# Projecting queries and keys two quads ahead in a gated cross-attention block

### Which function is being tuned?

```python
def xattn(query, key, value, mask, Wq, bq, Wk, bk, Wv, bv):
    Q = (query @ Wq.T + bq).reshape(B, Sq, H, hd).transpose(0, 2, 1, 3)
    K = (key @ Wk.T + bk).reshape(B, Skv, H, hd).transpose(0, 2, 1, 3)
    V = (value @ Wv.T + bv).reshape(B, Skv, H, hd).transpose(0, 2, 1, 3)
    scores = jnp.einsum('bhqd,bhkd->bhqk', Q, K) / scale
    scores = jnp.where(mask == 0, -jnp.inf, scores)
    attn = jax.nn.softmax(scores, axis=-1)
    return jnp.einsum('bhqk,bhkd->bhqd', attn, V).transpose(0, 2, 1, 3).reshape(B, Sq, H * hd)

def ffn(x, w_up, w_down):                # ternary weights, RMS-normalised input of each layer
    h = jax.nn.gelu(ternary_linear(x, w_up), approximate=False)
    return ternary_linear(h, w_down)

x = x + jnp.tanh(g_xattn[0]) * xattn(layernorm(x), ctx, ctx, mask, Wq, bq, Wk, bk, Wv, bv)
x = x + jnp.tanh(g_ffn[0]) * ffn(layernorm(x), w_up, w_down)
```

### What was edited?

The task that is done in each batch moves: a quad's Q and K are projected in the last two batches of the second quad before it (Q is copied out of PSUM in the first batch of the quad before it), and K of the second quad is projected before the loop. SyncE issues a quad's query transfers first, then loads x and the context (the context now three quads ahead), then the key transfers of the second quad. The two mask transfers become one, from a two-row copy of the mask. VectorE's layer norm runs its statistics in the last batch, their aggregation in the first and the normalisation in the second, instead of in batches 0, 1 and 2.

```diff
@@ -67,7 +67,7 @@
         exp_bias_quad = [sb(f"exp_bias_quad{p}", [KV, NB]) for p in range(2)]
         mask_all = sb("mask_all", [QUADS, NB * KV], I32)
         masked = sb("masked", [QUADS, NB * KV])
-        masked_row = sb("masked_row", [1, QUADS, NB * KV])
+        masked_rows = sb("masked_rows", [2, QUADS, NB * KV])
         minus_half = sb("minus_half", [128, B + 1])
         half = sb("half", [128, B + 1])
 
@@ -252,9 +252,9 @@
 
 
         XT, CT, QP, KP, VP = "x", "context", "Q", "K", "V"
-        tasks_at = {0: ((QP, 1),), 1: ((VP, 1),), 2: ((CT, 2),), 3: ((XT, 2), (KP, 2))}
+        tasks_at = {0: ((VP, 1),), 1: ((CT, 2),), 2: ((XT, 2), (KP, 2)), 3: ((QP, 2),)}
         first_tasks = ((CT, 0, k_bank[0]), (XT, 0, ps_p[:]), (KP, 0, k_bank[1]), (QP, 0, k_bank[3]),
-                       (VP, 0, k_bank[2]), (CT, 1, k_bank[0]), (XT, 1, ps_p[:]))
+                       (VP, 0, k_bank[2]), (CT, 1, k_bank[0]), (XT, 1, ps_p[:]), (KP, 1, k_bank[1]))
 
 
         def by_dimension(ap):
@@ -309,10 +309,9 @@
                                      k_all[par][64 * u + n:64 * u + 64:R, :]).then_inc(kdiag_ok[par], 16)
 
             def spread_mask(q, par):
-                for s in range(2):
-                    sp.dma_start(k_pairs[par][64 * s + 1:64 * s + 2].bitcast(F32).rearrange("p u n c -> p (u n) c"),
-                                 masked_row[:, bass.ds(q, 1), :].to_broadcast([1, PAIRS * R, NB * KV])) \
-                        .then_inc(kdiag_ok[par], 16)
+                sp.dma_start(k_pairs[par][1::64].bitcast(F32).rearrange("p u n c -> p (u n) c"),
+                             masked_rows[:, bass.ds(q, 1), :].to_broadcast([2, PAIRS * R, NB * KV])) \
+                    .then_inc(kdiag_ok[par], 16)
 
             def spread_q(q, par):
                 sp.wait_ge(q_ok, q + 1)
@@ -324,12 +323,15 @@
 
             sp.wait_ge(pad_ok, 3)
             sp.wait_ge(masked_ok, 1)
-            sp.dma_start(masked_row[:], masked[:]).then_inc(maskrow_ok, 16)
+            for n in range(2):
+                sp.dma_start(masked_rows[n:n + 1], masked[:]).then_inc(maskrow_ok, 16)
             spread_k(0, 0)
             spread_q(0, 0)
-            sp.wait_ge(maskrow_ok, 16)
+            sp.wait_ge(maskrow_ok, 32)
             spread_mask(0, 0)
             load_x(2, 0)
+            sp.wait_ge(ct_ps, 1)
+            load_context(2, 0)
             sp.wait_ge(pad_ok, 6)
             spread_k(1, 1)
             spread_mask(1, 1)
@@ -338,13 +340,12 @@
 
             def step(k, par, ahead):
                 q = 2 * k + par
+                if ahead:
+                    spread_q(q + 1, 1 - par)
                 if ahead == 3:
                     load_x(q + 3, 1 - par)
-                if ahead >= 2:
-                    sp.wait_ge(ct_ps, q + 1)
-                    load_context(q + 2, par)
-                if ahead:
-                    spread_q(q + 1, 1 - par)
+                    sp.wait_ge(ct_ps, q + 2)
+                    load_context(q + 3, 1 - par)
                 if ahead >= 2:
                     spread_k(q + 2, par)
                     spread_mask(q + 2, par)
@@ -497,8 +498,7 @@
 
             act.wait_ge(bias_ok, 1)
             for task, q, bank in first_tasks:
-                if (task, q) != (XT, 1):
-                    evacuate(task, q, q, bank)
+                evacuate(task, q, q, bank)
             act.activation(gelu_warm[:], tanh_g[:, 0:1], ACT.Exp).then_inc(exp_ok, EXP0)
 
             def high_part(q):
@@ -533,8 +533,8 @@
                         act.activation(probs[b % 2][:, 2 * u:2 * u + 2].rearrange("p r n s -> p (r n s)"),
                                        ps_k[0:KV, u * 1024:(u + 1) * 1024], ACT.Exp,
                                        bias=exp_bias_quad[par][:, b:b + 1], scale=SCALE).then_inc(exp_ok, 1)
-                        if (b, u) == (0, 0) and ahead:
-                            evacuate(XT, q + 1, 1 - par, ps_p[:])
+                        if (b, u) == (3, 0) and ahead == 2:
+                            evacuate(XT, q + 2, par, ps_p[:])
                     if ahead == 0 and b == 3:
                         for n, (dst, bank) in enumerate(((wu_t[:], ps_p[:]),
                                                          (wd_t[:].rearrange("p c d -> p (c d)"), down_bank))):
@@ -544,7 +544,7 @@
                     if b:
                         evacuate_late(q, par, ahead, b - 1)
                     elif ahead:
-                        evacuate(KP, q + 1, 1 - par, ps_p[:])
+                        evacuate(QP, q + 1, 1 - par, ps_p[:])
                     if ahead or b < 3:
                         maxima_to_rows(t + 1)
                     if ahead == 0 and b == 3:
@@ -668,6 +668,7 @@
             for task, q, bank in first_tasks:
                 if (task, q) == (CT, 1):
                     pe.wait_ge(v_ok, 1)
+                    pe.wait_ge(expb_ok, 1)
                 prepare(task, q, 0, q, bank)
                 if (task, q) == (KP, 0):
                     pe.wait_ge(maskf_ok, 1)
@@ -679,12 +680,12 @@
             mm.then_inc(o_ps, O0)
 
             def by_query_of_next(npar, times):
-                pe.wait_ge(kdiag_ok[npar], 16 * (PAIRS * R + 2) * times)
+                pe.wait_ge(kdiag_ok[npar], 16 * (PAIRS * R + 1) * times)
                 pe.wait_ge(qdiag_ok[npar], 16 * (R + PAIRS) * times)
 
             by_query_of_next(0, 1)
             by_query(0, 0, 0)
-            pe.wait_ge(ct_ok, 2)
+            pe.wait_ge(k_ok, 2)
             by_key(0, 0)
             pe.wait_ge(max_ok, 1)
             by_query(0, 0, 1)
@@ -701,7 +702,7 @@
             pe.wait_ge(max_ok, 4)
             by_query(2, 0, 0)
             pe.wait_ge(xt_ok, 2)
-            prepare(KP, 1, 0, 1, ps_p[:])
+            prepare(QP, 1, 0, 1, ps_p[:])
 
             def turn_y(q):
                 pe.wait_ge(y_ok, NB * (q + 1))
@@ -711,16 +712,16 @@
 
             def next_task(task, q, k, par):
 
-                if task == QP:
-                    pe.wait_ge(k_ok, q + 1)
-                elif task == VP:
+                if task == VP:
                     pe.wait_ge(q_ok, q + 1)
                 elif task == CT:
                     pe.wait_ge(v_ok, q)
                 elif task == XT:
                     pe.wait_ge(ct_ok, q + 1)
+                elif task == KP:
+                    pe.wait_ge(xt_ok, q + 1)
                 else:
-                    pe.wait_ge(xt_ok, q + 1)
+                    pe.wait_ge(k_ok, q + 1)
                 prepare(task, q, k, par, ps_p[:])
 
             def step(k, par, ahead):
@@ -924,6 +925,7 @@
                 maximum(t, t, 0)
                 maximum(t, t, 1)
             maximum(2, 2, 0)
+            normalise(2, 1, 0, 0)
             dve.wait_ge(x2_ok, X20)
 
             raws = [wu_raw[:].rearrange("p c d -> p (c d)"), wd_raw[:]]
@@ -996,12 +998,14 @@
                         dve.wait_ge(xb_ok, q + 1)
                     residual(t)
                     measure(t)
-                    if ahead == 2 and b == 1:
+                    if ahead >= 2 and b == 0:
                         dve.wait_ge(stats_ok, NB * (q + 3))
                     if ahead or b < 1:
                         maximum(t + 3, b + 3, 0)
-                    if ahead == 2 and b < 3:
-                        normalise(q + 2, k + 1, par, b)
+                    if ahead >= 2 and b < 2:
+                        normalise(q + 2, k + 1, par, b + 1)
+                    if ahead == 3 and b == 3:
+                        normalise(q + 3, k + 1 + par, 1 - par, 0)
                     if ahead == 1 and b == 1:
                         moments_of(0)
                     if ahead == 1 and b == 2:
@@ -1021,7 +1025,7 @@
                         low_part(0)
                         norm(1)
 
-            quads(dve, step)
+            quads_deep(dve, step)
             dve.memset(thresh[:], 0.0).then_inc(sqsum_ok, SUM0)
             dve.memset(rms_inv[:], 0.0).then_inc(res_ok, RES0)
             dve.memset(mean_sq[:], 0.0).then_inc(meansq_ok, MEANSQ0)
```

### What does the profiler show before the change?

The page is one execution under the profiler, slowest core; times in us unless marked ns, Lnnn a source line. Parts: engine busy times, 40 slices in busy tenths (PEclk is TensorE's granted clock), DMA queues, the critical chain, the costliest instruction groups (busy, mean ns, idle before and its releaser), DMA issues.

```text
span 327.3 us, 6727 instructions
## 1 busy us (share of the span) xinstructions
PE 249.4 (76%) x2460; PEld 146.7 (45%) x2460; DVE 204.3 (62%) x488; ACT 162.7 (50%) x262; POOL 94.7 (29%) x88
## 2 busy tenths in 40 slices
PE   3627791997699499499779959969885597878864
PEld 2313250544355164354435526434444465656643
DVE  5483460566277356446736736646685699999983
ACT  7220461366166247435726625633655676666750
POOL 6591000110110011011011011009120488888762
PEclk9975596599589669959958966985997779999996
DMA  6121025004101400500410130020000000111112
GB/s 141 22 80 50 2 69 158 0 14 111 41 2 34 126 0 23 138 0 9 109 43 0 37 91 0 32 69 2 2 0 2 0 0 9 54 35 32 32 34 64
DMA packets 19464, 13.62 MB, mean 42 GB/s; under 512 B 3048, under 2 KB 17272, under 8 KB 19448
## 3 DMA queue, kind: packets, MB, share of 16 engines
q1 hardware_dynamic: 19016, 13.21, 14.6%
q10 hardware_dynamic: 432, 0.20, 0.2%
HBM read 4.88 MB, written 2.10 MB: 21 GB/s over the span
## 4 chain that ended last, share of the span: by engine, by line
PE 36%; SPq 26%; DVE 14%; POOL 7%; issue 7%; DMA 6%; ACT 3%; DVEq 0%; POOLq 0%
SPq L308 11%; PE ps_k L637 8%; PE ps_o L656 7%; PE ps_q L629 7%; SPq L323 5%; DMA q_diag<-q_all 4%; DVE pair_sum L1040 4%; SPq L313 3%; POOL rms L446 3%; SPq L320 3%; PE ps_o L663 2%; PE ps_p L616 2%; PE ps_k L648 2%; POOL k_rows L436 2%; ACT k_all L488 2%
## 5 line engine op out<-in xcount | busy, mean ns | idle before, releaser
L862 DVE TENSOR_REDUCE neg_max<-ps_q 128x8 bf16<-128x960 f32 x64 | 73.8, 1153 | 54.5 <-PE ps_q L629 54.2
L533 ACT ACTIVATE probs<-ps_k,exp_bias_quad 120x1024 f32<-120x1024 f32 x64 | 68.6, 1111 | 23.0 <-PE ps_k L648 23.0
L629 PE MATMUL ps_q<-k_rows,q_pairs 64*128 64x480 f32 x128 | 37.6, 584 | 35.0 <-DMA q_diag<-q_all 31.5
L515 ACT ACTIVATE max_rows<-ps_o 128x128 bf16<-128x128 f32 x32 | 8.9, 277 | 82.7 <-PE ps_o L641 82.7
L637 PE MATMUL ps_k<-q_diag,k_all 32*120 32x512 f32 x256 | 46.0, 796 | 0.0
L656 PE MATMUL ps_o<-probs,v_blocks 120*32 120x128 f32 x1024 | 41.0, 310 | 5.3 <-DVE att L874 5.3
L378 POOL TENSOR_TENSOR rstd<-var_eps,minus_half 128x4 f32<-128x4 f32 x8 | 8.2, 1019 | 125.7 <-DVE var_eps L852 125.6
L436 POOL TENSOR_TENSOR k_rows<-act_h,k_rows 128x512 fp32r<-128x512 f32 x24 | 33.8, 1439 | 16.5 <-DVE k_rows L1035 16.5
L656 PEld LDWEIGHTS ps_o<-probs,v_blocks 120*32 120x32 f32 x1024 | 30.3, 123 | 16.9 <-DVE att L874 13.1
L629 PEld LDWEIGHTS ps_q<-k_rows,q_pairs 64*128 64x128 f32 x128 | 14.4, 221 | 51.8 <-issue 40.3
L871 DVE RECIPROCAL inv_den<-ps_o 128x16 f32<-128x16 f32 x33 | 8.5, 258 | 42.2 <-PE ps_o L663 42.2
(11 more groups left out here) (143 smaller groups left out, 408.3 us busy)
## 6 DMA issues: line engine op xcount, KB each, us to landing
xs<-in_x SPq DMA_DIRECT2D x8, 256.0 KB, 3.6
q_pairs<-q_all SPq DMA_DIRECT2D x16, 128.0 KB, 3.3
q_diag<-q_all SPq DMA_DIRECT2D x32, 64.0 KB, 2.3
context_in<-in_ctx SPq DMA_DIRECT2D x8, 240.0 KB, 4.0
k_rows<-k_all SPq DMA_DIRECT2D x64, 30.0 KB
out<-xs SPq DMA_DIRECT2D x7, 256.0 KB, 2.3
k_rows<-masked_row SPq DMA_DIRECT2D x16, 15.0 KB
wu_raw<-in_L_ffn_w_up SPq DMA_DIRECT2D x1, 256.0 KB, 3.1
```

The costliest lines, as they stand in the source:

```text
L533: act.activation(probs[b % 2][:, 2 * u:2 * u + 2].rearrange("p r n s -> p (r n s)"), ps_k[0:KV, u * 1024:(u + 1) * 1024], ACT.Exp, bias=ex ...
L629: mm = pe.matmul(ps_q[:, s * 512:s * 512 + R * KV], q_pairs[par][rows, u, b * S:(b + 1) * S], k_pairs[par][rows, u, :, b * KV:(b + 1) * KV ...
L862: dve.tensor_reduce(neg_max[b % 2][:, 2 * u:2 * u + 2, 0:R], ps_q[:].rearrange("p (r c) -> p r c", r=2)[:, :, 0:R * KV] .rearrange("p r (n ...
```

### How long did it take before?

| | |
|---|---|
| time, median of 3 (lowest to highest) | 327.79 us (327.07 to 329.35) |
| the profiled execution: its time / its span | 329.15 us / 327.3 us |
| TensorE matmul busy | 249.4 us (76%) |
| VectorE busy | 204.3 us (62%) |
| ScalarE busy | 162.7 us (50%) |
| GpSimd busy | 94.7 us (29%) |
| mean granted TensorE clock | 0.829 |
| share of the chain that ended last: TensorE, SyncE's queue, VectorE | 36%, 26%, 14% |

### Faster or slower?

Faster: a run takes 15.6% less time than it did.

The kernel after takes 277.53 us (median of 4, 275.38 to 277.87), the kernel before 328.12 us beside it: a ratio of 0.844 (95% interval 0.839 to 0.850). The profiled execution took 277.87 us, with a span of 276.0 us and a mean granted clock of 0.929 (before: 0.829). Now and then an execution takes over 1.5% longer than the fastest of its kernel, at a lower mean granted clock; the ratios to before leave such executions out, the medians do not.

The account below looks back on a forecast made before the run. TensorE was taken to set the attention part's pace, except for a once-a-quad stop for query transfers. Six quads saving 39 us and the first about 8 us make 47 us, from 327.8 to 281 us, range 273 to 293.

Parts of the forecast that it names:

- Queries out of the bank one batch earlier, transfers in time: Attention part: Q copied out 4.76 us earlier, so transfers land some 3 us before TensorE asks, less about 1 us.
- Queries issued first, worth up to 3.3 us a quad: SyncE's queue: issuing query transfers ahead of masks and loads saves up to 3.3 us more (103.66 to 106.98).
- The clock dip goes with the wait: Batch behind TensorE's wait: takes 7.5 us against 4.76 us elsewhere; the dip should vanish with the wait.
- A quad of 20.2 us at best, 21.1 us with small waits that come up instead: Attention quad, now 27.6 us: 7.4 us saved at best, 6.5 us taken to allow for small new waits.
- Six quads 39 us, the first 8 us: Attention part: six quads save 39 us, the first, with the longest wait of 7.0 us, about 8: 47 in all.
- Layer norm pieces: VectorE's layer norm, spread over other batches: no size given in the prediction; the experiments name it as a rival cause.

### Why was the prediction right?

The time predicted was 281 us (273 to 293), faster with a chance of 0.96. Measured were 277.53 us. The main cause is that the queries of the next quad now reach TensorE before it asks for them: seven waits of 31.5 us together are gone, and with them the batches behind each wait that ran at half the clock, another 20 us or so. The clock's share is measured by itself: with the waits kept but filled with useless matmuls, the kernel before took 309.07 us in place of 327.3 us (18.2 us; by the spans 19.9 us). In the attention part alone that gave 17.4 us, with six of the seven slow batches gone, 2.9 us for each. Seven at that price, an estimate, would be 20.3 us, and with the 31.5 us of waits 51.8 us; measured to the last scores by query, the attention part became 52.1 us shorter (238.7 to 186.6 us).

- *Queries out of the bank one batch earlier, transfers in time.* Right, and this is the part that counts: with the projections moved but SyncE's order and the two mask transfers as before, the kernel took 281.11 us, and 2.4 us of waits were left. In the quad shown the keys' transfers did hold the first issue back by some 1.2 us (62.45 to 63.60 us), as the prediction had allowed for with about 1 us.
- *Queries issued first, worth up to 3.3 us a quad.* Right as to direction. Alone, on the old projections, the kernel took 313.83 us in one run and 317.42 us in another; in the second, 14.4 us of the 31.5 us of waits are gone, about 2.1 us a quad, and each quad keeps a wait of over 2 us and a slow clock behind it. On top of the moved projections the order is worth some 3.6 us, hardly clear of noise. The two parts don't add up: once the projections are moved, little wait is left for the order to remove.
- *The clock dip goes with the wait.* Right. With late queries put back by eight useless transfers a quad, 21.9 us of waits cost 44.1 us, and the granted clock is 0.50 and 0.51 over the 10 us behind one. With the waits of the kernel before filled with useless matmuls, it is 1.00 behind six of them, and 0.50 behind the one where 2.49 us of idle time were left. The Trainium skill, page "TensorE: Matmul & The Clock Gate", section "Loop structure matters more than you think", has a long wait for a DMA ahead of matmuls as the case in which they run cold, at the lower clock; the traces agree, with 0.50 behind the waits before and 1.00 in the same place after.
- *A quad of 20.2 us at best, 21.1 us with small waits that come up instead.* The size was off: it is 19.9 us, 7.1 us less than the mean of 27.1 us before and not 6.5 us, since the allowance of 0.9 us a quad for new waits was hardly needed. In the quad shown TensorE is busy for 4.7 to 5.0 us of each 5 us, and the wait that grew most, for the attention output, went from 5.3 to 7.5 us over the whole span.
- *Six quads 39 us, the first 8 us.* The sum of 47 us was near the 50.6 us measured (51.3 us by the spans), in part by luck: one term was too large, one too small, and one left out. The six quads gave 42.8 us. The start gave 5.3 us: its wait of 7.0 us is gone, but TensorE gets there 1.7 us later than before, with a clock of 0.50 where it had been 0.86 from 40 to 44 us, and of 0.78 in place of 1.00 in the 4 us behind. Why the clock rose later there was not tested. And 3.2 us were left out of the sum: the slow batch behind the last of the seven waits is gone too (4.0 us), less 0.8 us in the stage behind it.
- *Layer norm pieces.* The prediction gave them no price. It is small but not nothing: with the statistics back in the first batch the kernel took 278.56 us, and that total hides 4.1 us more in the attention part (0.7 us a quad) behind a feed-forward stage that was 3.5 us shorter at a higher clock. So spreading the statistics is worth some 4 of the 52 us of the attention part. The normalisation itself had to move because the transposition of x moved.

### What carries over to other kernels?

A wait that recurs in a loop on an otherwise busy TensorE can cost more than its length: here 31.5 us of waits cost some 50 us, as the matmuls behind each ran at half the clock. So price it from the batch behind it too, by holding one matmul form's time there (2.08 us for the eight score matmuls by key) against its time elsewhere (1.13 us). And where the wait can't be removed, useless matmuls in its place can buy back the clock's share, as they did here in six quads of seven; in the other one, 2.49 us of idle time were left behind them, and the clock fell.

### What did the runs show that was not expected?

- Sixteen useless matmuls a quad, with no other change of substance, made the kernel before 19.9 us shorter by the spans, more than the reordering of its transfers did (14.0 us).
- Waits much shorter than those before cost the clock as well: behind one of 2.54 us (the kernel before with SyncE's order of after) it was 0.60 over the next 4 us, where it had been 1.00, and behind one of 1.81 us (the projections moved, SyncE's order as before) it was 0.50. Behind one of 0.56 us in that kernel it stayed at 1.00.
- The stage behind the last scores by query, which no edit touches, took 85.9 to 89.4 us in the profiles shown, with the granted clock over its first 40 us at 0.91 in the shortest case and 0.79 in the longest. So a difference of a few microseconds between two totals says little of the attention part, until the time to the last scores is read beside it.
- The kernel after still ran its first batch at a clock of 0.50 from 36 to 44 us; 22 useless matmuls ahead of and among the first scores took it from 277.53 to 272.32 us.
